# Self-attention of a Perceiver block with 64- and 32-wide TensorE tiles, masked keys and values taken straight from PSUM, and a new order of its pairs

## What was changed

- The masked keys hold 4 heads for every 64 rows of features instead of 8 heads for 128. They are made for 512 tokens at once, straight from the projection's PSUM, by four scaled copies each: ScalarE takes one half of the features, VectorE the other. The per-pair work on `kd` by VectorE and GpSimd is gone.
- A pair's scores are 8 matmuls of 64 rows, 64 columns and 256 moving columns, in place of 4 of 128 rows, 64 columns and 512 moving columns.
- ScalarE writes the values for all sequences from PSUM into a larger `vd` before the loop. A product with the values has a weight of 32 columns (two heads) and writes 32 partitions of PSUM with nothing summed; the values' bias is added when the product is copied, in two copies for one.
- TensorE's order in a round becomes projection of pair i-1, transposes of pair i, scores of pair i+3, product with the values of pair i. ScalarE's becomes copies of pair i, exp of pair i+2. VectorE's residual comes ahead of the second layer norm.
- The variances of the second layer norm are made one round earlier than its inverse roots, and ScalarE's square root for its first half comes after the exp of the last pair.
- GpSimd's clearing of `vd` waits for the first four normalised tiles, and its first expert weights are split ahead of the first subtraction. ScalarE and VectorE share the copies of the transposed input.

```diff
+        kbias = sb("kbias", [P, KT, 4])
+        qT = sb("qT2", [P, KT, TOK])
+        kd = sb("kd", [P, KT, 4, TOK])
+        vd = sb("vd", [P, NB, 8, 2 * DH2])
-        def diagonal(eng, i, e):
-            for o in range(2):
-                k = qkT[:, 2 + o, T * (2 * i + e):T * (2 * i + e) + T]
-                last = eng.tensor_tensor(kd[:, i % 2, e, o], k.unsqueeze(1).to_broadcast([P, 8, T]),
-                                         diag[:].unsqueeze(2).to_broadcast([P, 8, T]), ALU.mult)
...
         def _(pool):
             pool.memset(gates[:, :, NE:NX], 1.0).then_inc(ones_set, 1)
+            pool.wait_ge(xn_ready, NT // 2)
             pool.memset(vd[:], 0.0).then_inc(zeros_set, 1)
...
+            expert_weights(0, 0)
+            shift(0)
+            shift(1)
+            for i in range(NT):
+                normalise(i)
                 if i + 2 < NT:
-                    diagonals(i + 2)
+                    shift(i + 2)
...
+            def take_k(h, o):                      # ScalarE
+                act.wait_ge(qk_ps, 4 * h + 2 + o + 1)
+                for j in range(4):
+                    act.activation(kd_copy(o, j, h), ps_qk(4 * h + 2 + o), ACT.Identity, bias=kbias[:, o, j:j + 1],
+                                   scale=diag[:, j:j + 1]).then_inc(kd_act_ready, 1)
...
+            values(0)
+            values(1)
             split_weights(0, 0)
+            values(2)
+            values(3)
+            exp(0)
+            take_q(1, 0)
+            exp(1)
+            take_q(1, 1)
+            take_k(1, 0)
+            act.wait_ge(wv_in, 64)
+            for i in range(NT):
+                take_prT(i)
+                if i == NT - 1:
                     split_xnT(0)
                     split_xnT(1)
+                take_oT(i)
+                if i + 2 < NT:
+                    exp(i + 2)
+                if i == NT - 3:
+                    roots(1, slice(0, NT // 2))
...
+            take_k(0, 1)                           # VectorE
             scores(0)
-            diagonals(2)
             scores(1)
             for i in range(NT + 1):
                 if i < NT:
                     sums(i)
                 if i == 0:
-                    for n in range(2, NB // 4):
-                        take_v(n)
-                if i + 3 < NT:
-                    diagonals(i + 3)
+                    take_k(1, 1)
                 if i + 2 < NT:
                     scores(i + 2)
+                if i >= 1:
+                    residual(i - 1)
+                if i == NT - 3:
+                    dve.wait_ge(x2_stats_ready, NT // 2)
+                    variances(range(NT // 2))
                 if i == NT - 2:
-                    dve.wait_ge(x2_stats_ready, NT // 2)
                     inverse_roots(1, range(NT // 2))
                     normalise(x2, range(NT // 2))
-                if i >= 1:
-                    residual(i - 1)
...
             def scores(i):                         # TensorE
-                for e in range(2):
-                    tok = slice(T * (2 * i + e), T * (2 * i + e) + T)
-                    for o in range(2):
-                        last = pe.matmul(ps_a[T * e:T * e + T, 2 * (i % 2) + o, :], qkT[:, o, tok],
-                                         kd[:, i % 2, e, o].rearrange("p h k -> p (h k)"), start=True, stop=True)
+                for o in range(2):
+                    for e in range(2):
+                        tok = slice(T * (2 * i + e), T * (2 * i + e) + T)
+                        for g in range(2):
+                            rows = slice(T * g, T * g + T)
+                            last = pe.matmul(ps_a[T * e:T * e + T, 2 * (i % 2) + g, 4 * T * o:4 * T * o + 4 * T],
+                                             qT[rows, o, tok], kd[rows, o, :, tok], start=True, stop=True)
...
                         for m in range(4):
-                            last = pe.matmul(ps_c[:, i % 2, P * w + T * e:P * w + T * e + T],
-                                             vd[:, i % 2, 2 * e + w, P * m:P * m + P],
-                                             prT[:, i % 2, 4 * w + m, T * e:T * e + T], start=m == 0, stop=m == 3)
+                            last = pe.matmul(ps_c[32 * m:32 * m + 32, i % 2, P * w + T * e:P * w + T * e + T],
+                                             vd[:, 2 * i + e, 4 * w + m, :],
+                                             prT[:, i % 2, 4 * w + m, T * e:T * e + T], start=True, stop=True)
...
             for i in range(NT + 1):
-                if i + 2 < NT:
-                    scores(i + 2)
+                if i >= 1:
+                    project(i - 1)
...
                 if i < NT:
                     transpose_probs(i)
-                if i >= 1:
-                    project(i - 1)
+                if i + 3 < NT:
+                    scores(i + 3)
                 if i < NT:
                     multiply_v(i)
```

More of the change, by code:

```diff
@@ L662, in self_attention_and_experts @@
         bqk_s = sb("bqk_s", [P, 4])
-        bv = sb("bv", [P, P])
+        bv = sb("bv", [P, KT])
         bout = sb("bout", [P, D])
@@ L666, in self_attention_and_experts @@
         rank = sb("rank", [P, NE])
[L667 to L672, removed]
+        diag = sb("diag", [P, 4])
+        kbias = sb("kbias", [P, KT, 4])
+        qT = sb("qT2", [P, KT, TOK])
+        kd = sb("kd", [P, KT, 4, TOK])
+        vd = sb("vd", [P, NB, 8, 2 * DH2])
         pr = sb("pr", [P, 3, H2, T])
@@ L688, in self_attention_and_experts @@
         w_lo = sb("w_lo", [P, 2, 6, D], F32R)
-        act_a = qkT[:, 0].rearrange("p (m a) -> p m a", m=2)
-        hid = qkT[:, 1].rearrange("p (m a) -> p m a", m=2)
+        act_a = qT[:, 0].rearrange("p (m a) -> p m a", m=2)
+        hid = qT[:, 1].rearrange("p (m a) -> p m a", m=2)
         hid_hi = sb("hid_hi", [P, 2, KT, 512], F32R)
@@ L710, in self_attention_and_experts @@
         qk_ps = sem("qk_ps2")
-        qkT_ready = sem("qkT_ready")
+        xnT_act_ready = sem("xnT_act_ready")
+        qT_ready = sem("qT_ready")
         zeros_set = sem("zeros_set")
-        kd_pool = sem("kd_pool")
-        kd_dve = sem("kd_dve")
+        kbias_ready = sem("kbias_ready")
+        kd_act_ready = sem("kd_act_ready")
+        kd_dve_ready = sem("kd_dve_ready")
         vd_ready = sem("vd_ready")
         v_ps = sem("v_ps")
-        v_ready = sem("v_ready")
         sc_ps = sem("sc_ps")
@@ L760, in ps_qk, with kd_copy @@
             return ps_a[:, n, :] if n < 4 else ps_c[:, n % 2, :]
-        def diagonal(eng, i, e):
-            for o in range(2):
-                k = qkT[:, 2 + o, T * (2 * i + e):T * (2 * i + e) + T]
-                last = eng.tensor_tensor(kd[:, i % 2, e, o], k.unsqueeze(1).to_broadcast([P, 8, T]),
-                                         diag[:].unsqueeze(2).to_broadcast([P, 8, T]), ALU.mult)
-            return last
+        def kd_copy(o, j, h):
+            return kd[:, o, j, 512 * h:512 * h + 512]
         @block.sync
@@ L773, in _ @@
             sp.dma_start(bqk_s[:], bqk).then_inc(wqk_in, 16)
+            sp.dma_start(diag[:], diag_d).then_inc(wqk_in, 16)
             sp.dma_start(bout[:], bo.partition_broadcast(P)).then_inc(bout_in, 16)
             sp.dma_start(wvs[:], WV.rearrange("(t p) n -> p t n", p=P)).then_inc(wv_in, 16)
-            sp.dma_start(diag[:], diag_d).then_inc(wv_in, 16)
-            for e in range(2):
-                sp.dma_start(bv[T * e:T * e + T, :], bV[e].partition_broadcast(T)).then_inc(wv_in, 16)
+            sp.dma_start(bv[:], bV).then_inc(wv_in, 16)
             for e in range(2):
@@ L806, in _ @@
                 pool.tensor_tensor(x1b[:, n, :], x1[:, n, :], bout[:], ALU.add).then_inc(x1b_ready, 1)
[L808 to L815, removed]
             def normalise(i):
@@ L831, in split_xnT, with shift @@
                                    ALU.subtract).then_inc(xnT_lo_ready, 1)
-            diagonals(0)
-            diagonals(1)
-            for i in range(NT):
+            def shift(i):
                 pool.wait_ge(pmax_ready, i + 1)
@@ L838, in _ @@
                                    ALU.subtract).then_inc(shifted, 1)
-                if i >= 1:
-                    normalise(i - 1)
+            expert_weights(0, 0)
[3 more added lines that the diff above has]
+                normalise(i)
                 if i + 2 < NT:
-                    diagonals(i + 2)
-                if i == NT - 2:
-                    expert_weights(0, 0)
-            normalise(NT - 1)
+                    shift(i + 2)
             for m in range(4):
@@ L859, in _, with take_xnT, take_q, values @@
             roots(0, slice(NT - 1, NT))
[L860 to L868, removed]
+            def take_xnT(h, ps):
+                act.wait_ge(xnT_ps, 2 * h + 2)
+                act.activation(xnT[:, 1, 512 * h:512 * h + 512], ps, ACT.Copy).then_inc(xnT_act_ready, 1)
+            def take_q(h, o):
+                act.wait_ge(qk_ps, 4 * h + o + 1)
```

(131 more changed lines are left out.)

## The program it belongs to

```python
x = x + xattn(layernorm(x), ctx)                 # 16 heads of 64
x = x + attn(layernorm(x), qkv_w, qkv_b, ...)    # 16 heads of 16, over the 64 tokens of a sequence
x = x + ffn(layernorm(x), ...)                   # 8 experts, top 2, and 2 shared ones

def attn(x):                                     # x: [16, 64, 256]
    q, k, v = split(x @ qkv_w.T + qkv_b)         # [16, heads, 64, 16]
    s = einsum('bhid,bhjd->bhij', q, k) / 4 - slope[h] * abs(i - j)
    o = einsum('bhij,bhjd->bhid', softmax(s), v)
    return o @ out_w.T + out_b
```

## The kernel as it stood

| What | Value |
|---|---|
| median of 3 runs | 1679.17 us (1678.08 to 1682.43) |
| the profiled execution, its own time | 1680.06 us |
| its span in the profile | 1678.3 us |
| TensorE matmul busy | 1632.5 us (97%) |
| VectorE busy | 1216.5 us (72%) |
| ScalarE busy | 988.1 us (59%) |
| GpSimd busy | 968.4 us (58%) |
| mean granted TensorE clock | 0.99 |

### Profiler output for the unedited kernel

The page is one execution under the profiler, slowest core; times in us unless marked ns, Lnnn a source line. Parts: engine busy times, 40 slices in busy tenths (PEclk is TensorE's granted clock), DMA queues, the critical chain, the costliest instruction groups (busy, mean ns, idle before and its releaser), DMA issues. The chain is left out here.

```text
span 1678.3 us, 27290 instructions
## 1 busy us (share of the span) xinstructions
PE 1632.5 (97%) x8912; PEld 1295.5 (77%) x8912; DVE 1216.5 (72%) x1747; ACT 988.1 (59%) x1671; POOL 968.4 (58%) x622
## 2 busy tenths in 40 slices
PE   5999999999999999999999999999999997989999
PEld 4777778777777787777777877777777764788888
DVE  3867776777687777777777777877787886956555
ACT  3666665666566666665666666666666661443332
POOL 2657665766566657565657565756575764832120
PEclk9999999999999999999999999999999998989999
DMA  5202020202020202020101011101011002001110
GB/s 186 79 10 70 10 70 11 70 10 70 12 70 10 70 10 69 11 69 10 44 30 53 25 48 32 48 33 48 32 48 32 20 1 81 1 20 45 50 37 25
DMA packets 59337, 70.20 MB, mean 42 GB/s; under 512 B 3632, under 2 KB 58304, under 8 KB 59200
## 3 DMA queue, kind: packets, MB, share of 16 engines
q1 hardware_dynamic: 59200, 68.49, 13.0%
HBM read 67.43 MB, written 1.05 MB: 41 GB/s over the span
## 5 line engine op out<-in xcount | busy, mean ns | idle before, releaser
L269 POOL TENSOR_TENSOR pT_lo<-pex,pT_hi 128x512 fp32r<-128x512 f32 (+1 forms) x416 | 598.0, 1448 | 248.0 <-ACT pT_hi L337 245.5
L331 ACT ACTIVATE sT<-ps_s 128x512 f32<-128x512 f32 (+1 forms) x416 | 247.5, 595 | 453.8 <-DVE smax L472 350.6
L435 DVE TENSOR_TENSOR acc<-acc,pex 128x512 f32<-128x512 f32 (+1 forms) x352 | 363.9, 1034 | 0.1
L553 PE MATMUL ps_s<-qk_hi,ctxT_hi 128*128 128x512 f32 (+1 forms) x832 | 339.9, 409 | 7.7 <-issue 2.8
L567 PE MATMUL ps_o<-pT_hi,ctx_hi 128*128 128x512 f32 (+1 forms) x832 | 333.3, 401 | 4.6 <-POOL pT_lo L269 3.5
L472 DVE TENSOR_TENSOR smax<-ps_s,smax 128x512 f32<-128x512 f32 (+1 forms) x352 | 241.4, 686 | 125.4 <-PE ps_s L553 122.6
L553 PE MATMUL ps_s<-qk_lo,ctxT_hi 128*128 128x512 f32 (+1 forms) x832 | 329.8, 396 | 0.0
L567 PE MATMUL ps_o<-pT_lo,ctx_hi 128*128 128x512 f32 (+1 forms) x832 | 329.6, 396 | 0.0
L553 PE MATMUL ps_s<-qk_hi,ctxT_lo 128*128 128x512 f32 (+1 forms) x832 | 328.8, 395 | 0.0
L567 PE MATMUL ps_o<-pT_hi,ctx_lo 128*128 128x512 f32 (+1 forms) x832 | 327.1, 393 | 0.0
L461 DVE TENSOR_TENSOR pex<-sT,ps_m 128x512 f32<-128x512 f32 (+1 forms) x416 | 277.4, 673 | 8.1 <-PE ps_m L592 6.6
(11 more groups left out here) (160 smaller groups left out, 1897.3 us busy)
## 6 DMA issues: line engine op xcount, KB each, us to landing
ctx_raw<-in_ctx_dram SPq DMA_DIRECT2D x64, 384.0 KB, 3.7
ctxT_raw<-in_ctxT_dram SPq DMA_DIRECT2D x48, 384.0 KB, 4.0
w_raw<-in_experts_dram SPq DMA_DIRECT2D x10, 768.0 KB, 4.7
ctxT_raw<-in_ctxT_dram SPq DMA_DIRECT2D x16, 449.0 KB, 3.4
ctx_raw<-in_ctx_dram SPq DMA_DIRECT2D x16, 65.0 KB
wq<-in_Wq_dram SPq DMA_DIRECT2D x1, 1024.0 KB, 5.6
wkT<-in_WkT_dram SPq DMA_DIRECT2D x1, 1024.0 KB, 8.1
wv<-in_Wv_dram SPq DMA_DIRECT2D x1, 1024.0 KB, 8.7
```

Source lines behind the costliest of these rows:

```text
L269: pool.tensor_tensor(pT_lo[0:w, m0 % NH_, :], pex[0:w, m0 % NP_, :], pT_hi[0:w, m0 % NH_, :].bitcast(F32), ALU.subtract).then_inc(lo_done, 1)
L331: act.activation(sT[0:w, c, :], ps_s[0:w, BANK[c], :], ACT.Copy).then_inc(s_ready, 1)
L435: dve.tensor_tensor(acc[0:wk, :], q, p, ALU.add).then_inc(acc_done, 1)
L553: last = pe.matmul(ps_s[0:w, BANK[c], :], a[:, t, keys(c)], b[:, u0 % 2, t, u0 // 2 % 2, :], start=t == 0 and k == 0, stop=t == KT - 1 and ...
```

## On the chip

New time over old: 0.9848, so faster.

The changed kernel took 1653.66 us (median of 4 runs, 1651.73 to 1659.98) against 1680.45 us for the kernel before: a ratio of 0.9848, with a 95% interval of 0.9817 to 0.9879, so 20 to 31 us less. The prediction was 1658 us, 1648 to 1668.

The account below looks back on a forecast made before the run. TensorE and VectorE, both nearly full, were taken to bound the loop at about 7.3 us a pair. Savings of 14 us in the loop, 5 at its end and 4 ahead sum to 23; 21 kept gives 1658 us, range 1648 to 1668.

Parts of the forecast that it names:

- VectorE and TensorE both nearly full, both relieved: Loop over pairs: both engines nearly full at about 7.3 us a pair; the change leaves TensorE 4.8 us, VectorE 4.4.
- TensorE's price of the small tiles: Loop: product with the values falls from 3.68 us by about 2.5; scores priced as before; TensorE left at 4.8 us.
- 5.3 us a round, as an allowance for waits: Loop: each pair goes round all engines, waiting in their orders, so 5.3 us a round; about 14 us saved over seven steps.
- The end of the loop, 5 us: Last two products: 6.7 us over two ordinary rounds; moving the square root behind the last exp takes 5 us away.
- Ahead of the loop, 4 us net: Before the loop: later clearing saves nearly 5 us on four normalised tiles; key copies and values give some back, 4 net.
- The strongest way to the other side, a loop at 1.2 GHz throughout: Loop: less busy TensorE stays at 1.2 GHz, rounds take about 9.6 us, time about 1686 us; slower overall given 0.03.

## Review

### Why the prediction came out as it did

The main cause of the measured 26.8 us (ratio 0.9848) is that the time of one pair, a round, fell from 7.4 to about 4.5 us, which with shorter last rounds makes 20 us over the seven steps from the first product with the values to the last; 7 us more came ahead of the loop. The round could fall since three limits that stood close together went at once: VectorE's load of 7.43 us, TensorE's load of about 7.3 us, and a ring of waits through TensorE's order that takes 6.4 us by itself. Each was tried by itself. With only the products made narrow, the kernel before stayed at 7.43 us a round and took 1677.69 us (0.9993). With the wide products put back into the changed kernel the round was 7.46 us and the time 1668.19 us; with the masked keys' work put back on VectorE and GpSimd, 7.43 us and 1664.24 us; with TensorE's old order put back (projection and scores at their old places), 6.4 to 8.1 us after the first round and 1672.55 us. In each of the three the interval of the ratio lies clear of the changed kernel's. The three returns, 61, 41 and 76% of the gain (each by 20 to 25 points either way, an estimate from these intervals), add up to far more than the whole: they are no shares of it, since whichever limit is put back holds the round for the others too. The smaller tiles of the scores, and ScalarE's writing of the values ahead of the loop, were not taken back alone.

- **VectorE and TensorE both nearly full, both relieved:** held. The masked keys left VectorE's round (2.93 us), which became 4.53 us with no idle time. The prediction had 4.4.
- **TensorE's price of the small tiles:** mis-sized, twice on the safe side. The product with the values was put at 1.17 us, after a row with weights of 64 columns, and took 0.65; the scores were "priced alike" at 1.94 and took 1.09. Sixteen instructions of 256 columns start 64 ns apart. The old scores, with 512 columns each, started 235 ns apart (eight in 1.88 us), which is 118 ns for 256 columns, so tiles on different rows and columns of the array ran side by side. The Trainium skill says the same in its page "TensorEngine Tiling (Array Packing)", section "Key Properties": different tiles can load weights and multiply in parallel; the trace agrees, with these 64 ns. TensorE's work in a round was then 3.8 us and not 4.8. With the 0.75 us for which the projection waits for ScalarE's copy of the product just ahead of it, TensorE's own round is about 4.4 us (1438.94 to 1443.30, a round with no other wait), close behind VectorE's 4.53.
- **5.3 us a round, as an allowance for waits:** this step failed, since it named no wait. The rounds between the first and the last two took 3.9 to 4.7 us. The first took 9.8 us: VectorE has the second half's masked keys and the scores of pair 2 ahead of the sum of pair 1 in its order, and stood idle for 3.04 us before those keys while that sum could have been made. These two misses cancelled by luck: seven rounds of 5.3 us and the 1.7 us left for the end make 38.8 us, and 38.9 were measured.
- **The order of TensorE's instructions:** left out of the sum. The diff had it in plain sight: the projection moved ahead of the next transposes. In the old order it closes a ring within one round (residual, sum, scaling, transposes, projection, residual: 6.40 us at 2.4 GHz). The kernel before has the same order, and there 7.4 us of load lay over the ring; with both loads gone the old order holds the round, as the run with it shows. With the projection ahead, the way from a pair's sum to its own residual spreads over two rounds: it leads from one sum at 1440.98 us through scaling, transposes, scores, product, copy and projection, which ends at 1449.08, to the residual at 1449.25, which VectorE starts as soon as it is free. So in two of VectorE's rounds (9.06 us) the ring just fits.
- **The end of the loop, 5 us:** about right in sum, by luck, since most of it had another cause than the one named. The last two steps exceeded two ordinary rounds by 6.7 us before and by 2.3 us after. The prediction took its 5 us from moving the square root behind the last exp. With the root put ahead again, the last three steps grew by 2.2 us, and the time by an amount that the runs can't tell from none. With only the products made narrow in the kernel before, and the root left where it was, the last two steps exceeded two ordinary rounds by 1.0 us instead of 6.7. So the wide products account for most of the excess in these profiles: one of them took 6.93 us at 1.2 GHz, where the small ones took 1.08 at that clock.
- **Ahead of the loop, 4 us net:** too small; it was 6.8. The first four normalised tiles fell from 6.31 to 1.38 us as forecast, and the first projection starts 4.4 us earlier after the last statistics of cross-attention (5.0 us instead of 9.3). Taken alone, the wait that keeps the clearing away from those tiles is worth 2.8 of this, and no more because the projection then waits for a transfer until 1397.04 us. The rest was there with the clearing beside the tiles too, which took 4.62 us beside a clearing of 3.51 us and 6.31 beside one of 4.36; the buffer of the values became smaller by the change, not larger (4096 columns against 5120). The first projections took 8.76 us instead of 10.03, at a granted clock of 0.81 instead of 0.70. The copies of the keys and the values gave nothing back: from the transposes right behind those projections to the first product it was 21.8 us instead of 23.0.
- **The strongest way to the other side, a loop at 1.2 GHz throughout:** did not come. The granted clock was 0.66 in the 10 us around the long first step and 1.00 in the next 30. With the old order, where TensorE waited 2.3 to 4.3 us for each pair, it was 0.66 to 0.99 over the same part of the loop.

Whether the new order alone would do anything in the kernel before was not tried; by VectorE's 7.43 us it should not. Whether the first step shrinks with the sum of pair 1 ahead of the second half's keys was not tried either.

### What to carry to other kernels

Where two engines are nearly full, follow the ring as well: write down, for one round, the chain from an in-order instruction back to itself, and compare it with the loads. A change that lifts only the highest of three limits is worth the distance to the second, which may be nothing, and one that lifts only the second leaves the round as it is (7.43 us with the narrow products alone); test each part by taking it back from the finished kernel and not only by adding it to the old one. An allowance "for waits" in a sum is a place where a dependency has not been looked up.

### What was new of the hardware

- Small tiles overlap more than their streaming time suggests: 32 instructions with weights of 32 columns and 64 moving columns took 0.58 us from the first to the next instruction's start (1451.23 to 1451.81 with the narrow products alone), 18 ns each. At the pace of the old scores (512 columns in 235 ns) 64 columns take 29 ns. The Trainium skill, "TensorE: Matmul & The Clock Gate", section "Back-to-back issue gap", puts instructions of up to 64 columns at about 25 ns at the least; over four column tiles the measured 18 ns are below that, and the measurement decides.
- The same idle time left different clocks. With the old order, a gap of 2.83 us stood ahead of transposes that took 1.09 us, and one round later a gap of 2.83 us ahead of ones that took 1.97.
- GpSimd's clearing of its buffer slowed VectorE's four normalisations from 1.38 to 4.62 us, whereas in the kernel after a copy of 128x512 from PSUM took 0.69 us on VectorE with the clearing beside it, and 0.69 us without. The Trainium skill, "GPSIMD Engine Reference", section "Specifications", lists GpSimd's SBUF interfaces as shared with VectorE; the slower normalisations agree with that.
